# Two residual layers on one core: another order of low parts, high parts and loads where batch 0 meets batch 1

## What was changed

Four places change. VectorE writes the low parts of y (tiles 4 to 7) ahead of the first sum of batch 1, one by one between the low parts of W1. ScalarE writes all high parts of W1 right behind those of y, and the high parts of x of batch 1 stand among those of weight units 0 and 1. SyncE queues the x of every batch from 1 on behind unit 1, where it was behind unit 3. In batch 1 two sums of y, not three, stand ahead of the low part of unit 7. GpSimd does two diagonals ahead of the low part of the LoRA A.

```diff
@@ sync
             for b in range(1, NB):
-                for u in range(HT):
+                for u in range(PAIR):
                     load_weights(b, u)
                 for g in range(XG):
                     load_x(b, g)
-                for u in range(HT, RING):
+                for u in range(PAIR, RING):
                     load_weights(b, u)
@@ gpsimd
             w0_diagonal(1, 0)
+            w0_diagonal(1, 1)
             lora_a_low(0)
-            w0_diagonal(1, 1)
@@ scalar
             w1_high(HT)
             for o in range(HT, KT):
                 y_high_first(o)
+            for k in range(HT + 1, KT):
+                w1_high(k)
             lora_a_high(0)
-            w1_high(HT + 1)
-            weights_high(1, 0)
-            w1_high(HT + 2)
-            w1_high(HT + 3)
-            weights_high(1, 1)
             lora_b_high(0)
             lora_b_copy(0, 0)
+            weights_high(1, 0)
             x_high(1, 0)
             x_high(1, 1)
+            weights_high(1, 1)
+            lora_b_copy(0, 1)
             x_high(1, 2)
-            lora_b_copy(0, 1)
             x_high(1, 3)
@@ vector
             w1_low(HT - 1)
+            y_low_first(HT)
             w1_low(HT)
+            y_low_first(HT + 1)
+            w1_low(HT + 1)
+            y_low_first(HT + 2)
+            y_low_first(HT + 3)
             weights_sum(1, 0)
-            for o in range(HT, KT):
-                y_low_first(o)
-            w1_low(HT + 1)
+            w1_low(HT + 2)
             weights_sum(1, 1)
-            w1_low(HT + 2)
+            w1_low(HT + 3)
             weights_low(1, 0)
-            w1_low(HT + 3)
-            weights_low(1, 1)
             x_low(1, 0)
             x_low(1, 1)
+            weights_low(1, 1)
+            h_low(0)
             weights_sum(1, 2)
-            h_low(0)
             x_low(1, 2)
@@ vector, later
             weights_sum(1, 7)
-            for o in range(HT - 1):
-                y_sum(1, o)
+            y_sum(1, 0)
+            y_sum(1, 1)
             weights_low(1, 7)
-            y_sum(1, HT - 1)
+            y_sum(1, 2)
+            y_sum(1, 3)
```

## The computation

```python
def layer0(x, W, b, coeff, mask):
    sign = (2 * mask - 1).astype(x.dtype)
    return einsum('bsi,oi->bso', x, W) + b + einsum('bsi,bio->bso', x, sign) * coeff[:, None, None]

def layer1(x, slot, W, b, lora_As, lora_Bs):
    h = einsum('bti,bir->btr', x, lora_As[slot])
    return einsum('bti,oi->bto', x, W) + b + einsum('btr,bro->bto', h, lora_Bs[slot]) * 2.0

x = x + layer0(x, W0, b0, coeff, mask)
x = x + layer1(x, W1, b1, lora_As, lora_Bs)
```

## Baseline

| | us |
|---|---|
| median of three runs | 382.88 (381.47 to 383.01) |
| profiled execution | 383.19 |
| its span | 380.3 |
| TensorE busy | 370.1 (97%) |
| VectorE busy | 309.5 (81%) |
| ScalarE busy | 205.1 (54%) |
| GpSimd busy | 88.1 (23%) |

### Profiler output for the unedited kernel

The page is one execution under the profiler, slowest core; times in us unless marked ns, Lnnn a source line. Parts: engine busy times, 40 slices in busy tenths (PEclk is TensorE's granted clock), DMA queues, the critical chain, the costliest instruction groups (busy, mean ns, idle before and its releaser), DMA issues.

```text
span 380.3 us, 5433 instructions
## 1 busy us (share of the span) xinstructions
PE 370.1 (97%) x1934; PEld 312.0 (82%) x1934; DVE 309.5 (81%) x372; ACT 205.1 (54%) x315; POOL 88.1 (23%) x116
## 2 busy tenths in 40 slices
PE   6899899999999999999999999999999999999996
PEld 6789777888788887888788887888878887888875
DVE  4998799998898799986897869965899659987613
ACT  5583576276547576436652656525573457527520
POOL 1355521407005321033100450013300331001300
PEclk9999989999999999999999999999999999999999
DMA  7999996999619991399907995189923999073002
GB/s 248 383 386 385 335 387 257 274 371 385 247 50 281 394 386 52 123 323 391 325 0 233 351 387 191 48 263 382 387 83 120 311 395 334 3 244 137 0 0 110
DMA packets 47691, 94.73 MB, mean 249 GB/s; under 512 B 3610, under 2 KB 4658, under 8 KB 47666
## 3 DMA queue, kind: packets, MB, share of 16 engines
q1 hardware_dynamic: 44848, 85.73, 65.0%
q10 hardware_dynamic: 2754, 8.66, 5.7%
q0 software_dynamic: 64, 0.01, 0.0%
HBM read 86.00 MB, written 8.39 MB: 248 GB/s over the span
## 4 chain that ended last, share of the span: by engine, by line
PE 87%; SPq 5%; DMA 5%; DVE 1%; issue 1%; POOL 0%; DVEq 0%
PE bank L549 36%; PE bank L518 27%; PE bank L524 14%; PE bank L560 4%; DMA ring_raw<-in_mask 3%; PE bank L598 3%; PE bank L590 2%; DMA ring_raw<-in_w 2%; SPq L314 1%; SPq L310 1%; SPq L309 1%; SPq L307 1%; SPq L306 1%; DVE ring_raw L999 0%; PE bank L473 0%
## 5 line engine op out<-in xcount | busy, mean ns | idle before, releaser
L549 PE MATMUL bank<-w_two,y_two 128*128 128x512 f32 x600 | 141.5, 390 | 0.1
L701 ACT ACTIVATE ring<-ring_raw,coeff_neg 128x1024 fp32r<-128x1024 f32 (+1 forms) x68 | 75.0, 1102 | 113.2 <-DVE ring_raw L999 112.7
L549 PEld LDWEIGHTS bank<-w_two,y_two 128*128 128x128 f32 x600 | 111.6, 188 | 23.9 <-issue 0.4
L518 PE MATMUL bank<-x_two,ring 128*128 128x512 f32 x448 | 126.8, 394 | 0.0
L999 DVE SCALAR_TENSOR_TENSOR ring_raw<-ring_raw,coeff_two 128x1024 f32<-128x1024 int32 (+1 forms) x68 | 84.3, 1253 | 16.0 <-DMA ring_raw<-in_mask 13.4
L389 POOL TENSOR_TENSOR ring_raw<-ring_raw,ident 128x128 f32<-128x128 f32 x64 | 45.6, 732 | 220.2 <-DMA ring_raw<-in_w 220.2
L1009 DVE SCALAR_TENSOR_TENSOR ring<-ring_raw,coeff_neg,ring 128x1024 fp32r<-128x1024 f32 (+1 forms) x68 | 85.1, 1259 | 9.5 <-ACT ring L701 8.6
L518 PEld LDWEIGHTS bank<-x_two,ring 128*128 128x128 f32 x448 | 78.0, 188 | 11.6
L524 PE MATMUL bank<-x_two,ring 128*128 128x256 f32 x448 | 78.0, 281 | 0.0
L524 PEld LDWEIGHTS bank<-x_two,ring 128*128 128x128 f32 x448 | 70.6, 189 | 8.4
L1081 DVE TENSOR_TENSOR y_raw<-bank,y_raw 128x256 f32<-128x256 f32 x56 | 20.7, 419 | 22.4 <-ACT y_raw L739 22.4
(11 more groups left out here) (50 smaller groups left out, 233.3 us busy)
## 6 DMA issues: line engine op xcount, KB each, us to landing
ring_raw<-in_w SPq DMA_DIRECT2D x60, 512.0 KB, 8.5
ring_raw<-in_mask SPq DMA_DIRECT2D x60, 512.0 KB, 9.4
x_both<-in_x SPq DMA_DIRECT2D x31, 256.0 KB, 6.0
out<-z_rows ACTq DMA_DIRECT2D x15, 512.0 KB, 8.1
w_raw<-in_w SPq DMA_DIRECT2D x12, 512.0 KB, 11.4
b_raw<-in_lora_b SPq DMA_DIRECT2D x8, 448.0 KB, 3.7
ring_raw<-in_w SPq DMA_DIRECT2D x8, 256.0 KB, 6.1
ring_raw<-in_mask SPq DMA_DIRECT2D x8, 256.0 KB, 6.3
```

Source lines behind the costliest of these rows:

```text
L518: pe.matmul(layer0_bank(b, o)[:, 0:2 * T], w, x_two[:, k // PAIR, :, k % PAIR, :], start=(k == 0), stop=False, skip_group_check=True)
L549: ins = pe.matmul(bank[:], y_two[:, q, k, yp, :], w1_two[wp][:, j, k, :], start=(start and k == 0 and n == 0), stop=False, skip_group_chec ...
L701: act.activation(wc_hi[:, e % RING, lo:hi], sums[:, e % RING, lo:hi], ACT.Identity, bias=coeff_neg[:, b:b + 1]).then_inc(wc_hi_done, 1)
```

## On the chip

The kernel needs nearly the same time, 0.3% less.

The changed kernel takes 381.25 us (median of 22 runs, 380.57 to 383.15), the kernel before 382.56 us (22 runs, 381.28 to 384.81). The ratio is 0.997, interval 0.9957 to 0.9982: about 1.1 us or 0.3% faster. A gain of 3.0 us was forecast.

What follows compares the result with a forecast made beforehand. TensorE was taken as the bound: 2.3 us of wait plus 1.7 us of low clock made 4.0 us, less 1.0 us waiting for VectorE, so 382.88 - 3.0 = 379.9 us, range 378.4 to 381.9.

Steps and rivals of the forecast that it cites:

- The low part of y moved ahead of the sum takes away TensorE's wait: From 46.1 to 48.36 us TensorE waits 2.28 us for y's low part, tile 4; moved, it need not stop.
- The clock stays up, worth 1.7 us more: Behind TensorE's gap ending at 48.36 us, the low clock costs 0.97 + 0.72 = 1.7 us; expected to stay up.
- VectorE's work is the same, and it gains the 2.03 us of idle time: Up to batch 1's last low weights, VectorE does equal work without its 2.03 us wait for the mask.
- One y sum less ahead of the last low weights gains 0.36 us: In batch 1's first layer, one y sum (0.36 us) leaves the path; last low weights ready about 80.5, not 82.89 us.
- VectorE holds TensorE only at the end of batch 1's first layer, for 1.0 us: TensorE wants the last low weights at 79.5 us, ready about 80.5: it waits 1.0 us, leaving 3.0 us gain.
- The later weight units 2 and 3 may starve TensorE: Units 2 and 3 load 2.7 us later; an emptied queue starves TensorE 4 to 5 us: 384.5 us; chance of slower 0.05.

## Review

### Why the prediction was right in direction and wrong in size

A gain of 3.0 us was forecast, and 1.1 came. The main cause of the small gain: once TensorE no longer stood still, VectorE was the bound at the end of batch 0 already. TensorE was through at 58.0 us, 4.0 us earlier than before, and then waited 1.55 us for the low part of h (an input of the four closing matmuls, the low-rank term of layer 1), which VectorE finished at 59.46 us, 1.9 us earlier than before (61.38). With the two GpSimd subtractions that ran beside VectorE turned into fills with zeros, VectorE was 1.6 us earlier still, the wait was gone and the kernel took 379.02 us, 2.0 us less by the ratios to the kernel before (0.9918 against 0.997).

Point by point:

- "The low part of y moved ahead of the sum takes away TensorE's wait": right. The wait of 2.28 us became 0.0, and 40 matmuls ran in one piece. The time given for that low part, 44.6 us, was where the low part of W1, tile 4, had ended; it ran at 43.77, behind that of tile 3, and nothing hangs on the difference.
- "The clock stays up, worth 1.7 us more": right for the profiled execution, mis-sized for the median. In 19 of 29 executions of the kernel before the mean granted clock was 0.999 or more in spite of the same gap, so the median had little of it to win back. In the other 10 it was 0.994 to 0.996, yet their median span was only 0.35 us longer (380.05 against 379.70). The likely reason is that a faster TensorE met VectorE there too; no trace shows it, but with the same two subtractions turned into fills in the kernel before, the executions at the upper clock had a median span 1.2 us shorter (378.5 us, 10 executions), and the two at the lower clock 0.2 us shorter. The Trainium skill (TensorE: Matmul & The Clock Gate, What's actually happening) says that the chip's activity window runs freely and does not start anew with the kernel; that one gap lowers the clock in some executions and not in others agrees with it.
- "VectorE's work is the same, and it gains the 2.03 us of idle time": this is the step that failed, and with it the wait for h was put at nothing. VectorE's last low weights of batch 1 came 1.2 us earlier, not 2.4. A new idle time of 0.67 us stands ahead of the moved low part of y, which had to wait for ScalarE's high part. And VectorE's operations grew: GpSimd's first pair of diagonals and its low part of LoRA A ran before in VectorE's idle time, the second pair beside low parts of y, which took no longer for it (0.48 us each). In the changed kernel they ran beside VectorE's work on the weights. Three operations at 45.81, 49.11 and 50.52 us took 1.40, 1.48 and 1.62 us, 0.18 + 0.26 + 0.34 = 0.8 us more than their 1.22, 1.22 and 1.28. That leaves 2.03 - 0.67 - 0.8 = 0.6 us; at the low part of unit 5 VectorE's lead was 0.7 us (70.76 against 71.46).

  At h one more thing counts: the sum of unit 2, which took 2.31 us ahead of it before, now stands behind it. With that and the 2.03 us the low part of h would have come at 61.38 - 2.31 - 2.03 = 57.0 us, in time for TensorE at 58.0. It came 2.4 us later, and the terms are the idle 0.67 us, the 0.8 us of the three operations, and 1.0 us because the second subtraction of GpSimd now lengthens another operation ahead of h (2.31 us, where it took 1.27 with the subtractions gone), and no longer the sum: together 2.5 us.
- "One y sum less ahead of the last low weights gains 0.36 us": it gained nothing. The low part waited 0.55 us for ScalarE's high part, so the chain of sum, high part and low part sets its start, not VectorE's queue. VectorE's lead grew from 0.7 to 1.2 us ahead of that place, because GpSimd's later diagonals ran beside other operations of VectorE than before: three became 0.75 us shorter in sum and two 0.3 us longer. No run tested that cause.
- "VectorE holds TensorE only at the end of batch 1's first layer, for 1.0 us": the place was right, and between the closing matmuls and the second layer of batch 1 TensorE lost 2.44 - 1.59 = 0.85 us of its lead, nearly all of it there. The earlier place, the wait for h, was missed; it lost 1.55 us. The sum from the two traces is 2.28 + 1.7 - 1.55 - 0.85 = 1.6 us at the start of batch 1's second layer, and 1.4 us of span (380.3 to 378.9) in the profiled executions; the medians of all runs differ by 1.3 us, and by 1.1 us by the ratio.
- "The later weight units 2 and 3 may starve TensorE": they did not. From 61 to 78 us, over their use, TensorE had no wait, and the DMA share stayed at 1.04 or more from 44 to 61 us, so the queue did not run empty. With x queued behind unit 3 again and all else changed, the kernel took 383.99 us, 2.5 us more by the ratios; the early x is what lets ScalarE's new order work. The y move alone, in the old order of all else, took 383.01 us, no faster than before: the low part of LoRA B then came late, behind a copy on ScalarE that stood behind parts of x, and TensorE waited 2.50 us ahead of the closing matmuls.

### What to carry to other kernels

Before a wait on the pacing engine is counted as gain, walk on along its timeline and write beside each later input how much earlier its producer will be, and how long before its use it was ready already. The gain can be no more than the smallest sum of these two. At h it was 1.9 + 0.6 = 2.5 us (TensorE's lead there was 2.4), at the last low weights of batch 1 it was 1.2 + 0.6 = 1.8 (TensorE's 1.7). The first short one was some 13 us behind the gap. A producer's lead is counted from its own new order and its own new waits. An idle time of VectorE is not free room if GpSimd works in it; work moved in there also meets GpSimd's. And a loss behind a low clock should be looked up in several executions before it enters a sum, since one profile shows only one of its two cases.

### What the runs showed of the hardware

- A VectorE operation with two SBUF inputs that starts during a GpSimd subtraction ends about 1.1 us after that subtraction ends, as if it ran only then. A GpSimd operation from 54.05 to 55.52 us, and VectorE's from 54.29 to 56.60; another from 51.19 to 53.29, and VectorE's from 52.06 to 54.37; alone VectorE's take 1.2 to 1.3 us. The Trainium skill (SBUF — State Buffer, Who interferes with whom) says that the second to start blocks until the first is done, when GpSimd reads SBUF, and not when it only writes: the traces agree. Beside a fill by GpSimd from 54.56 to 55.08 us, which reads nothing, a VectorE operation took 1.27 us, and a pair of low parts of x that started during the fill took 1.28, as without one.
- It goes the other way too: GpSimd's small low part of LoRA A took 0.59 us while VectorE stood idle and 1.58 us beside it.
- The longer the wait of TensorE, the oftener the clock fell: behind 1.55 us in 3 of 22 executions (mean 0.996 or less), behind 2.13 us in 2 of 12, behind 2.28 us in 10 of 29, behind 2.50 us in 8 of 12, behind 3.06 us in 11 of 12. With no such wait, in the changed kernel with the subtractions turned into fills, it fell in none of 6. The waits are those of one profiled execution of each kernel, and that the clock of the others fell behind the same wait is an assumption.
